# Six dense blocks instead of four in pass 1 of a graph network, and 20 instead of 22 in passes 2 and 3

## The chip, the cores and the metric

The kernel runs on one core of a Trainium2 chip. A core has five engines that run their own instruction queues beside each other: TensorE (PE), VectorE (DVE), ScalarE (ACT), GpSimd (POOL) and SyncE (SP, which here only issues transfers). The metric is the device time of one execution in microseconds (us); times are medians of several runs.

## The reference

A stack of four graph layers over 6250 nodes of 256 features and 106250 edges (50000 drawn pairs in both directions and a loop on each node, sorted by destination). Each layer's result is added to its input and normalised:

```python
x = _layernorm(x + _L0_gnn_ref(x, edge_index, weight, attn_l, attn_r))
x = _layernorm(x + _L1_gnn_ref(x, W, edge_index))
x = _layernorm(x + _L2_gnn_ref(x, edge_index, edge_weight, W1, b1, W2, b2))
x = _layernorm(x + _L3_gnn_ref(x, W, edge_index))
```

Layer 0 is an attention layer that needs the features of the first 6250 edges only. Layer 1 projects (`h = x @ W`) and sums, for each destination, the rows `h[src]` scaled by the two degrees. Layer 2 does such a step twice, with a weight on each edge and a ReLU after it. Layer 3 is again a sum without weights, in the other direction. So the heavy part is four sums over 106250 edges, each of rows of 256 floats: "passes" 1 to 4 of the kernel (1: layer 1; 2 and 3: the two steps of layer 2; 4: layer 3).

## The kernel before

The nodes lie in 49 blocks of 128 (`NBK`). The edges that end in one block are laid out as 18 chunks of 128 edges (`NC`). A pass sums a block in one of two ways.

*Sparse.* For each chunk, POOL gathers the 128 source rows from a table in HBM into one of seven slots `Gs` (line 2785, `NG` = 7), VectorE makes a 128 x 128 one-hot matrix of the destinations (`M`, line 1690, in pass 1; `Mr`, line 1694, in passes 2 and 3), and PE multiplies the two and adds into the block's bank (lines 2654 and 2656). In passes 2 and 3 the rows carry weights and are split in a high and a low part: ScalarE scales the rows (line 2179, `R`), VectorE makes the low part (line 1701), and one multiply of 512 columns takes both. `R` is a ring of 5 in pass 2 and 7 in pass 3, `Mr` one of 8 and 10 (`RINGS`, `HOTS`). The wait of a gather for its slot is for the multiply (pass 1) or the low part (passes 2 and 3) seven chunks earlier. The passes hand out their work by chunk: after each sparse chunk PE does what a list has due there.

*Dense.* The adjacency of the whole block, 49 tiles of 128 x 128, is multiplied with the projected rows, which lie in SBUF (`H`): 49 "units". Passes 2 and 3 do this for the last `ND` = 22 blocks with the weighted adjacency `aw`, which SP loads from HBM, seven units in one transfer of 448 KB (line 2810); a unit is line 2606, f32, which PE runs as two matmuls. The units stand between the sparse chunks of the same pass, as `dense_of` spreads them: 22 x 49 units over 27 x 18 = 486 chunks. Pass 1 does it for the blocks in `D1`, with counts in place of weights (`unit1`, line 2584). Their sum builds up in one bank, `PT`, so the units of one such block must end before the next one's counts begin; `spread_units` lays them over the chunks in between. Pass 1 has 45 sparse blocks, 810 chunks.

The adjacency is itself built in pass 1, beside the sums, one block after the other in the order `BORDER`, at a pace that is set in sparse chunks (`pace`): a block that is weighted later gets 17.9 parts, one of `D1` 14.4, a plain one 11.5. For a weighted block PE does six small matmuls at each of 26 positions (line 2556), with ScalarE and VectorE splitting the weights (lines 2234, 1886); for a block of `D1` it counts (lines 2538, 2542) and ScalarE takes the counts out and casts them (2252, 2258); for a plain one it makes the pairs that pass 4 needs, as for all (2527). SP stores the weighted tiles.

```python
work = [17.9 if b >= NBW else 14.4 if b in D1 else 11.5 for b in BORDER]
...
first, last = ([PACE[BORDER.index(b) + n] for b in D1] for n in (0, 1))
room = min(y - x for x, y in zip(last, first[1:])) - 24
return [[int(x + 4 + u * room / NBK) for u in range(NBK)] for x in last]
```

Pass 0 (layer 0) lies ahead of this, and pass 4 behind it; neither has sparse or dense blocks of these kinds.

Of the kernel before, what the change touches and what calls it, by code (L numbers as in the profile page):

```python
# [6 lines left out]
F32R = mybir.dt.float32r  # L7
# [8 lines left out]
P = 128  # L16
# [7 lines left out]
NK = NBK * NC  # L24
NPR = 25
NPOS = NPR + 1
ND = {2: 22, 3: 22}
NB0 = {p: NBK - n for p, n in ND.items()}
DN0 = {2: 0, 3: ND[2] * 7, 4: (ND[2] + ND[3]) * 7}
NDW = max(ND.values())  # L30
NBW = NBK - NDW
D1 = [1, 7, 13, 19]
GB1 = [b for b in range(NBK) if b not in D1]
G1 = {b: n for n, b in enumerate(GB1)}
PW = {b: i for i, b in enumerate([*range(NBW, NBK), *D1])}
NC1 = 13
# [30 lines left out]
CAST_PARTS = [(0, 3), (3, 5), (5, 7)]  # L67
KEYS_AT = 11
NAW, NR = 4, 3
RINGS, HOTS = {2: 5, 3: 7}, {2: 8, 3: 10}  # L70
ROWS_BEFORE, HOTS_BEFORE, SUMS_LATER = {2: 3, 3: 4}, {1: HOT_AHEAD, 2: 2, 3: 3}, {2: 3, 3: 4}
CLOSE_BY = 24
FILL_C = 1
# [196 lines left out]
def chunks_of(p):  # L270

    return (len(GB1) if p == 1 else NB0[p]) * NC


def dense_of(p, k):

    return min(ND[p] * NBK, LEAD[p] + k * (ND[p] * NBK - LEAD[p]) // (chunks_of(p) - SLACK[p]))

# [17 lines left out]
def pace():  # L296

    work = [17.9 if b >= NBW else 14.4 if b in D1 else 11.5 for b in BORDER]
    scale = (chunks_of(1) - FIRST_PAIR - LAST_PAIR) / sum(work)
# [22 lines left out]
def spread_units():  # L322

    first, last = ([PACE[BORDER.index(b) + n] for b in D1] for n in (0, 1))
    room = min(y - x for x, y in zip(last, first[1:])) - 24
# [6 lines left out]
def complete(p):  # L332

    if p == 1:
        return sorted([(NC * (n + 1), b) for n, b in enumerate(GB1)] + [(ks[-1] + 1, b) for ks, b in zip(UNITS1, D1)])
    done = [(NC * (b + 1), b) for b in range(chunks_of(p) // NC)]
# [9 lines left out]
def follow_pass(p):  # L346
# [4 lines left out]
    for k, b in complete(p):  # L351
# [12 lines left out]
        elif p == 1:  # L364
            for at_, name in ((0, "wsum"), (0, "wmask"), (0, "wdeg"), (0, "sum"), (1, "stat"), (2, "aggr"), (3, "vpe"), (5, "newton0"),
                              (6, "newton1"), (7, "newton2"), (8, "newton3"), (9, "nmr"), (9, "d2")):
                if name != "wsum" or b in D1:
                    V_.append((k + at_, (name, b)))
# [166 lines left out]
def head_steps():  # L535
# [3 lines left out]
    end = chunks_of(3)  # L539
    k0 = min(k for k in range(end) if dense_of(3, k) >= ND[3] * NBK) + 2  # L540
    there = {b: d + 1 for d, (kind, b) in FOLLOW[3][1] if kind == "table"}
# [304 lines left out]
def program(nc, a, out):  # L846
# [6 lines left out]
    with ExitStack() as ctx:  # L853
# [8 lines left out]
        def tiles(stack):  # L862
            return lambda n, s, d=F32: stack.enter_context(nc.sbuf_tensor(n, s, d))
# [3 lines left out]
        sb = tiles(whole)  # L867
# [17 lines left out]
        sb = tiles(last)  # L885
# [8 lines left out]
        sb = tiles(passes)  # L894
        H = sb("H", [P, NBK, D])
        rows4 = ExitStack()
        sb = tiles(rows4)
# [4 lines left out]
        sb = tiles(early)  # L902
# [23 lines left out]
        sb = tiles(late)  # L926
# [5 lines left out]
        sb = tiles(passes)  # L932
# [46 lines left out]
        Mr = [sb(f"Mr{i}", [P, P], F32R) for i in range(NM)]  # L979


        def hots_behind(name, dtype):

            edges = ExitStack()
            t_ = tiles(edges)(name, [P, NBK, NC], dtype)
            edges.close()
            sb(f"{name}_kept", [P, NBW, NC], dtype)
            Mr.extend([sb(f"Mr{len(Mr) + i}", [P, P], F32R) for i in range(3)])
            sb(f"{name}_rest", [P, 16])
            return t_  # L990

        idx = hots_behind("idx", U32)
        dlo = sb("dlo", [P, NBK, NC])
        wD = hots_behind("wD", F32)
        iot, ident, ones = sb("iot", [P, P]), sb("ident", [P, P]), sb("ones", [P, P])
        pid = sb("pid", [P, 1])
# [22 lines left out]
        sb = tiles(fourth)  # L1019
        key4, idx4 = sb("key4", [P, NMP, 2, SELF + 1]), sb("idx4", [P, NMP, 2, NCOL + NOWN], U32)  # L1020
        degrees_ = ExitStack()
        sb = tiles(degrees_)
# [7 lines left out]
        sb = tiles(fourth)  # L1030
# [4 lines left out]
        sb = tiles(passes)  # L1035
# [1317 lines left out]
        def tensor(e):  # L2353
# [235 lines left out]
            def unit(p, u):  # L2589
# [5 lines left out]
                if s_ == 0:  # L2595
                    if d >= 2:
                        w.wait_ge(s_v, at["bias", b - 2] if p == 3 else at["sum", 2, b - 2])
                    elif p == 3:
                        w.wait_ge(s_v, at["sum", 2, NBK - 2 + (d - ND[2]) % 2])
                    else:  # L2600
# [404 lines left out]
```

## Time and profile before

| | us |
|---|---|
| median of 3 runs | 3673.53 (3672.85 to 3682.44) |
| the profiled execution | 3679.73, of which 3677.8 are its span |
| pass 0 | 0 to 255 of the span |
| pass 1 | 255 to 1558 |
| pass 2 | 1558 to 2360 |
| pass 3 | 2360 to 3108 |
| pass 4 | 3108 to 3678 |
| busy over the span | PE 3175.1 (86%), VectorE 2375.4 (65%), POOL 2320.6 (63%), ScalarE 1724.3 (47%) |

The profile is of one execution; its time is 6.2 us above the median of the runs. Its rows name an engine, the line of the program, the operation, and the tiles as out<-in. Times of a stage are read from rows of that stage. The idle time ahead of an instruction is given with what ended it; "issue" means that nothing in the profile ended it, and "remote" that the releaser is not known. PE's busy times are modelled at their ends.

### The profile page before, as it was taken

The page shows a single profiled execution, that of the slowest core. Times are in us where ns is not written, and L with a number is a line of the kernel's source. Part 1 is how long each engine was busy: PE and PEld are TensorE (multiplying, and loading weights), DVE is VectorE, ACT ScalarE, POOL GpSimd, SP SyncE. Part 2 cuts the span into 40 slices and gives each one's busy share as a digit, 9 for nine tenths or more (in the row PEclk, how much of TensorE's full clock was granted, in tenths as well). Part 3 has the DMA queues.
Part 4 walks back from the last instruction along what each step waited for, and adds up shares of the span by engine and source line. Part 5 has one row for each costly group of instructions (what it writes and reads, how often), then busy time and mean ns, then how long its engine had stood idle before and what let it go on. Part 6 is the DMA issues. An engine that isn't in the chain of part 4 may idle for free.

```text
span 3677.8 us, 57876 instructions
## 1 busy us (share of the span) xinstructions
PE 3175.1 (86%) x18573; PEld 2535.7 (69%) x18573; DVE 2375.4 (65%) x8643; ACT 1724.3 (47%) x4617; POOL 2320.6 (63%) x2251
## 2 busy tenths in 40 slices
PE   6887887888888888788998989889989989989998
PEld 5666666766666666577777777777777777767676
DVE  5766776777777777556666666455555556566666
ACT  2556555656656656523333333333433335344444
POOL 5636666766666666656666666566666665566663
PEclk8989999999999999899999999999999999999999
DMA  5346665666666666865655656566656666656564
GB/s 175 101 145 190 199 199 180 210 191 199 202 187 204 192 192 206 258 187 178 181 182 179 190 181 184 166 188 187 199 185 196 191 189 213 235 184 203 189 194 130
DMA packets 329904, 693.19 MB, mean 188 GB/s; under 512 B 64598, under 2 KB 169500, under 8 KB 328698
## 3 DMA queue, kind: packets, MB, share of 16 engines
q1 hardware_dynamic: 215102, 392.17, 32.2%
q0 software_dynamic: 105680, 289.13, 27.4%
q10 hardware_dynamic: 8812, 8.11, 0.7%
q8 instruction: 152, 2.49, 0.3%
q14 instruction: 158, 1.29, 0.1%
HBM read 511.23 MB, written 177.95 MB: 187 GB/s over the span
## 4 chain that ended last, share of the span: by engine, by line
PE 70%; DVE 12%; issue 7%; another core or an unknown queue 5%; ACT 3%; DMA 2%; POOL 1%; ACTq 0%; SPq 0%; DVEq 0%
PE PS L2606 24%; PE PS L2711 9%; PE PS L2654 7%; PE PS L2656 6%; PE PS L2556 4%; PE PS L2391 3%; PE PS L2696 3%; PE PS L2527 3%; PE PS L2392 2%; PE PS L2584 2%; DVE soh L1882 1%; DVE M L1690 1%; PE PS L2364 1%; DVE doh L1881 1%
## 5 line engine op out<-in xcount | busy, mean ns | idle before, releaser
L2785 POOL DMA_INDIRECT Gs<-T,idx x1782 | 1869.7, 1049 | 990.3 <-issue 342.9
L2606 PE MATMUL PS<-H,aw 128*128 128x256 f32 x4312 | 1142.0, 390 | 51.1 <-issue 42.6
L2606 PEld LDWEIGHTS PS<-H,aw 128*128 128x128 f32 x4312 | 827.1, 195 | 199.3 <-issue 76.2
L2179 ACT ACTIVATE R<-Gs,wD 128x256 fp32r<-128x256 f32 x972 | 467.0, 504 | 925.8 <-PE PS L2656 463.8
L1701 DVE SCALAR_TENSOR_TENSOR R<-Gs,wD,R 128x256 fp32r<-128x256 f32 x972 | 467.4, 481 | 613.9 <-ACT R L2179 308.0
L2656 PE MATMUL PS<-R,Mr 128*128 128x512 f32 x972 | 570.3, 588 | 27.8 <-issue 14.4
L2654 PE MATMUL PS<-Gs,M 128*128 128x257 f32 x1620 | 544.4, 421 | 15.1 <-issue 5.6
L2799 POOL DMA_INDIRECT G<-T,idx x312 | 323.1, 1036 | 224.2 <-DVE Mr L2014 65.3
L2711 PE MATMUL PS<-HH,cr 128*128 128x512 f32 x1617 | 439.5, 399 | 3.3 <-DVE cr L1971 3.0
L2711 PEld LDWEIGHTS PS<-HH,cr 128*128 128x128 f32 x1617 | 309.4, 192 | 73.8 <-DVE cr L1971 4.2
L2556 PEld LDWEIGHTS PS<-wdoh,soh 128*128 128x128 bf16 x3432 | 241.0, 100 | 169.7 <-issue 58.8
L2556 PE MATMUL PS<-wdoh,soh 128*128 128x128 bf16 x3432 | 288.5, 226 | 76.3 <-issue 25.5
L2246 ACT CAST atp<-PS 128x512 bf16<-128x512 f32 (+1 forms) x441 | 246.6, 564 | 176.7 <-PE PS L2527 107.7
L2527 PE MATMUL PS<-soh,doh 128*128 128x256 bf16 x931 | 229.5, 286 | 94.9 <-issue 23.6
L2654 PEld LDWEIGHTS PS<-Gs,M 128*128 128x128 f32 x1620 | 280.8, 204 | 40.8 <-issue 14.3
L1690 DVE TENSOR_SCALAR M<-iot,dlo 128x128 f32<-128x128 f32 x810 | 233.0, 290 | 88.7 <-PE PS L2654 65.3
L1694 DVE TENSOR_SCALAR Mr<-iot,dlo 128x128 fp32r<-128x128 f32 x972 | 287.8, 297 | 0.0
L2328 ACT CAST R<-G 128x256 fp32r<-128x256 f32 x312 | 123.8, 404 | 258.5 <-PE PS L2696 198.6
L1882 DVE TENSOR_TENSOR soh<-iob,clf 128x512 bf16<-128x512 bf16 (+1 forms) x591 | 240.3, 407 | 0.0
L2656 PEld LDWEIGHTS PS<-R,Mr 128*128 128x128 f32 x972 | 189.3, 195 | 66.7 <-issue 22.1
L2265 ACT COPY awp<-PS 128x512 f32<-128x512 f32 (+1 forms) x286 | 162.3, 570 | 141.9 <-PE PS L2556 90.4
L1881 DVE TENSOR_TENSOR doh<-irepD,clb 128x256 bf16<-128x256 bf16 (+1 forms) x591 | 168.9, 286 | 76.8 <-remote 23.8
(337 smaller groups left out, 4632.6 us busy)
## 6 DMA issues: line engine op xcount, KB each, us to landing
aw<-AW SPq DMA_DIRECT2D x308, 448.0 KB
AW<-awp SPq DMA_DIRECT2D x264, 256.0 KB
AT<-atp SPq DMA_DIRECT2D x392, 128.0 KB
br<-AT SPq DMA_DIRECT2D x56, 896.0 KB
Gs<-T,idx POOLq DMA_INDIRECT x1782
AT<-atf SPq DMA_DIRECT2D x49, 256.0 KB
T<-H SPq DMA_DIRECT2D x96, 128.0 KB
cr<-AT SPq DMA_DIRECT2D x7, 1024.0 KB
```

The lines of the kernel that those rows point to most:

```text
L1694: ins = e.tensor_scalar(Mr[hot][:, :], iot[:, :], dlo[:, b, c:c + 1], None, ALU.is_equal)
L1701: done(e.scalar_tensor_tensor(out=both[:, D:2 * D], in0=G[slot][:, 0:D], scalar=wD[:, b, c:c + 1], in1=both[:, 0:D].bitcast(F32), op0=ALU. ...
L1882: done(e.tensor_tensor(twos(soh[n_ % NB][:, 0:g, :]), twos(iob[:, :].unsqueeze(1).to_broadcast([P, g, D])), clf[j][:, j0:j0 + g, :].unsque ...
L2179: e.activation(R[at_][:, 0:D], G[slot][:, 0:D], ACT.Copy, scale=wD[:, k // NC, k % NC:k % NC + 1]).then_inc(s_rw, 1)
L2527: ins = e.matmul(ps, d_, s_, start=j != own + 1, stop=True)
L2556: ins = e.matmul(ps[:, h * P:(h + 1) * P], soh[n_ % NB][:, q, h * P:(h + 1) * P], wdoh[n_ % NB][:, t, :, q], start=j != own + 1 and h == 0 ...
L2606: ins = e.matmul(ps, aw[n_ % NAW][:, s_ % 7, :], rows_in(p)[:, s_, :], start=s_ == 0, stop=s_ == NBK - 1)
L2654: e.matmul(ps, M[m % NM1][:, :], G[slot][:, 0:D + 1], start=c == 0, stop=c == NC - 1).then_inc(s_mm, 1)
L2656: e.matmul(ps, Mr[HOTS_AT[m][0]][:, :], R[ROWS_AT[m][0]][:, :], start=c == 0, stop=c == NC - 1).then_inc(s_mm, 1)
L2711: ins = e.matmul(bank4(s)[:, :], cr[(j + 1) % 2][:, bb, (s % 4) * P:(s % 4 + 1) * P], HH[:, :, b, :], start=b == 0, stop=b == NBK - 1)
L2785: e.indirect_dma_start(G[slot][:, 0:D], None, TAB[p][0:N, :], bass.IndirectOffsetOnAxis(ap=idx[:, block_of(p, k), k % NC:k % NC + 1], axis ...
L2799: e.indirect_dma_start(G4[:, n_ % NG4, :], None, TAB[4][0:N, :], bass.IndirectOffsetOnAxis(ap=idx4[:, s_ // 2, s_ % 2, c:c + 1], axis=0)). ...
```

## The change

`D1` has six blocks instead of four, and `ND` is 20 instead of 22 in both passes. So pass 1 has 43 sparse blocks (774 chunks) and 294 units instead of 45 (810) and 196; passes 2 and 3 have 29 sparse blocks (522 chunks) and 980 units each instead of 27 (486) and 1078; 20 blocks are built with weights instead of 22, six with counts instead of four, and 23 plain ones as before. The ring of one-hots in pass 3 has eight places instead of ten, as the indices and weights of two more sparse blocks are kept in SBUF in their place.

```diff
-ND = {2: 22, 3: 22}
+ND = {2: 20, 3: 20}
...
-D1 = [1, 7, 13, 19]
+D1 = [1, 5, 9, 13, 17, 21]
...
-RINGS, HOTS = {2: 5, 3: 7}, {2: 8, 3: 10}
+RINGS, HOTS = {2: 5, 3: 7}, {2: 8, 3: 8}
...
-            Mr.extend([sb(f"Mr{len(Mr) + i}", [P, P], F32R) for i in range(3)])
-            sb(f"{name}_rest", [P, 16])
+            Mr.extend([sb(f"Mr{len(Mr) + i}", [P, P], F32R) for i in range(2)])
+            sb(f"{name}_rest", [P, 104])
```

On PE in pass 1, where the first counted block's units begin, a unit (2584) stood ahead of every second or third sparse chunk (2654), with the builds of a weighted block (2556), of the pairs (2527) and of the permutation (2513) between them. Before:

```order
L2584 MATMUL PS<-H,cf 128x256
L2654 MATMUL PS<-Gs,M 128x257
L2556 MATMUL PS<-wdoh,soh 128x128 x6
L2527 MATMUL PS<-soh,doh 128x256 x2
L2513 MATMUL PS<-OHP,S 128x52 x2
L2364 MATMUL PS<-ident,X 128x128
L2365 MATMUL PS<-ident,X 128x128
L2654 MATMUL PS<-Gs,M 128x257
L2556 MATMUL PS<-wdoh,soh 128x128 x12
```

and at the same place now:

```order
L2584 MATMUL PS<-H,cf 128x256
L2654 MATMUL PS<-Gs,M 128x257
L2556 MATMUL PS<-wdoh,soh 128x128 x12
L2527 MATMUL PS<-soh,doh 128x256
L2584 MATMUL PS<-H,cf 128x256
L2654 MATMUL PS<-Gs,M 128x257
L2556 MATMUL PS<-wdoh,soh 128x128 x6
L2527 MATMUL PS<-soh,doh 128x256
L2513 MATMUL PS<-OHP,S 128x52 x2
L2584 MATMUL PS<-H,cf 128x256
```

The 49 units of a block lay over 138 chunks (the first block's over chunks 58 to 195); now they lie over 51 (57 to 107), one ahead of each chunk, and the next chunks have none until the next counted block is built.

On PE in pass 3, in the middle, two units (2606) or three stood between two sparse multiplies (2656). Before:

```order
L2656 MATMUL PS<-R,Mr 128x512
L2606 MATMUL PS<-H,aw 128x256 x2
L2656 MATMUL PS<-R,Mr 128x512
L2364 MATMUL PS<-ident,X 128x128
L2365 MATMUL PS<-ident,X 128x128
L2606 MATMUL PS<-H,aw 128x256 x3
L2656 MATMUL PS<-R,Mr 128x512
```

and now two, or one:

```order
L2656 MATMUL PS<-R,Mr 128x512
L2606 MATMUL PS<-H,aw 128x256 x2
L2656 MATMUL PS<-R,Mr 128x512
L2606 MATMUL PS<-H,aw 128x256
L2656 MATMUL PS<-R,Mr 128x512
L2606 MATMUL PS<-H,aw 128x256 x2
```

A chunk had 2.2 units on the mean, and has 1.9; each pass has 36 chunks more.

## Rows read from the trace of the kernel before

**Rows 1.** Windows by stage: window, length, busy us (instructions) of PE, PEld, DVE, ACT, POOL

```profile
255.00:1558.00 1303.00, 1076.58 (x8585) 831.46 (x8585) 938.69 (x3862) 778.77 (x2413) 864.04 (x803) 0.93 0.65 199
1558.00:2360.00 802.00, 723.22 (x3829) 586.81 (x3829) 487.41 (x1668) 278.50 (x637) 513.93 (x487) 0.96 0.60 182
2360.00:3108.00 748.00, 672.62 (x2918) 559.30 (x2918) 425.59 (x1560) 296.67 (x711) 486.42 (x486) 0.95 0.61 190
```

**Rows 2.** Instructions by line, pass 2 from its second gather: busy, mean ns, idle before

```profile
L2785 POOL DMA_INDIRECT Gs<-T,idx x485 | 511.5, 1055 | 250.9 <-issue 83.6 <-DVE Mr L1694 61.0 <-DVE R L1701 54.6
...
L2179 ACT ACTIVATE R<-Gs,wD 128x256 fp32r<-128x256 f32 x486 | 234.7, 504 | 492.1 <-PE PS L2656 240.5 <-DMA Gs<-T,idx 117.1 <-remote 106.9
L1701 DVE SCALAR_TENSOR_TENSOR R<-Gs,wD,R 128x256 fp32r<-128x256 f32 x486 | 233.9, 481 | 293.3 <-ACT R L2179 167.4 <-issue 124.4
L1694 DVE TENSOR_SCALAR Mr<-iot,dlo 128x128 fp32r<-128x128 f32 x485 | 147.9, 306 | 0.0
```

**Rows 3.** Instructions by line, pass 3 from its second gather

```profile
L2785 POOL DMA_INDIRECT Gs<-T,idx x485 | 485.5, 1001 | 251.8 <-issue 97.0 <-DVE Mr L1694 92.6 <-DVE R L1701 23.5
```

**Rows 4.** Timeline of POOL in pass 2: start, length, instruction, idle before

```profile
2319.03 0.94 POOL L2785 DMA_INDIRECT Gs<-T,idx  x1 [0.30 <-issue]
2320.28 0.95 POOL L2785 DMA_INDIRECT Gs<-T,idx  x1 [0.30 <-issue]
...
2330.99 0.95 POOL L2785 DMA_INDIRECT Gs<-T,idx  x1 [3.50 <-DVE R L1701]
```

**Rows 5.** Timeline of PE, same stretch (two matmuls are a unit)

```profile
2320.22 1.46 PE L2606 MATMUL PS<-H,aw 128*128 128x256 f32 x6
...
2324.39 0.59 PE L2656 MATMUL PS<-R,Mr 128*128 128x512 f32 x1
2324.81 1.03 PE L2606 MATMUL PS<-H,aw 128*128 128x256 f32 x4
2325.49 0.58 PE L2656 MATMUL PS<-R,Mr 128*128 128x512 f32 x1
...
2326.58 0.58 PE L2656 MATMUL PS<-R,Mr 128*128 128x512 f32 x1
2330.95 1.19 PE L2391 MATMUL PS<-Wt,xT 128*128 128x256 f32 x2 [3.79 <-ACT H L2091]
```

**Rows 6.** Timelines of ScalarE and VectorE, same stretch

```profile
2329.54 0.91 ACT L2179 ACTIVATE R<-Gs,wD 128x256 fp32r<-128x256 f32 x2 [4.81 <-remote]
...
2329.65 0.48 DVE L1655 SCALAR_TENSOR_TENSOR hb<-PS,d,hb 128x256 f32<-128x256 f32 x1 [4.79 <-remote]
```

**Rows 7.** Timeline of POOL: first long wait in pass 2, last in pass 3

```profile
1613.09 0.96 POOL L2785 DMA_INDIRECT Gs<-T,idx  x1 [2.52 <-issue]
...
3082.13 1.22 POOL L2785 DMA_INDIRECT Gs<-T,idx  x1 [2.89 <-DVE Mr L1694]
```

**Rows 8.** Instructions by line, pass 1

```profile
L2785 POOL DMA_INDIRECT Gs<-T,idx x803 | 864.0, 1076 | 434.4 <-PE PS L2654 226.3 <-issue 160.5 <-remote 47.6
...
L2556 PE MATMUL PS<-wdoh,soh 128*128 128x128 bf16 x3432 | 288.5, 226 | 76.3 <-issue 25.5 <-ACT wdoh L2234 19.9 <-DVE M L1690 5.4
...
L2542 PE MATMUL PS<-doh,soh 128*128 128x128 bf16 x208 | 25.7, 227 | 4.6 <-ACT counts L2252 2.0 <-ACT atp L2246 1.4 <-issue 1.1
L2538 PE MATMUL PS<-clb,doh 128*128 128x3 bf16 x104 | 17.2, 173 | 0.0
```

**Rows 9.** Busy time, windows by built block: weighted, plain, counted, weighted; all 49

```profile
282.90:318.40 35.50, 26.80 (x242) 20.72 (x242) 26.25 (x107) 22.38 (x70) 22.50 (x22) 0.90 0.67 206
...
1130.20:1147.30 17.10, 13.52 (x115) 10.92 (x113) 13.10 (x59) 8.93 (x31) 12.63 (x11) 1.00 0.69 212
...
1181.60:1207.20 25.60, 19.80 (x197) 15.26 (x194) 18.79 (x78) 15.53 (x49) 15.77 (x17) 1.00 0.66 199
...
1494.70:1528.20 33.50, 24.95 (x216) 19.28 (x216) 23.16 (x92) 21.72 (x59) 24.53 (x22) 0.95 0.78 240
...
sum 1279.70, PE 1060.83 PEld 820.91 DVE 929.73 ACT 774.32 POOL 855.09; mean PE 21.65 PEld 16.75 DVE 18.97 ACT 15.80 POOL 17.45
```

## The prediction

> **What bounds the kernel now.** I read the busy times by stage first, then in each stage who waits for whom, then the timeline of one long wait.
>
> In passes 2 and 3 PE has work for 90% of the time [rows 1], which alone would make PE the bound. The gathers tell something else. From the second gather of a pass on, POOL takes 1.055 us for each in pass 2 and 1.001 us in pass 3, with 250.9 and 251.8 us of idle time before them [rows 2, 3]. Between two gathers that wait for nothing POOL needs 0.30 us [rows 4]; over 485 gathers that is 145.5 us. What is left, 105.4 and 106.3 us, is the time in which POOL is held back. A gather's own interval is thus 1.355 us in pass 2 and 1.301 us in pass 3, and the gathers with these intervals fill 657 and 631 us, of 762 and 737 us with all their waits. POOL is held 14% of the time and PE is idle 10% of it: both are nearly full, and what each loses is lost together.
>
> It is lost in few places. 32 gathers of pass 2 and 33 of pass 3 wait over 1.8 us; the rows show the first of pass 2 and the last of pass 3 [rows 7]. They come every 20 to 25 us, and wait 93.9 and 93.3 us in all, 84.3 and 83.4 us beyond their own 0.30. [Rows 4 to 6] show one. POOL fills the seven slots from 2319.03 on, a gather every 1.25 us, and then stands until 2330.99, since the oldest row is not lowered [rows 4]. PE has gone on to a multiply at 2326.58 with the rows that lie ready, and takes up work at 2330.95 [rows 5]. ScalarE, which must scale the next row, and VectorE, which must take a finished sum out of PSUM, have waited 4.8 us, and go on together, at 2329.54 and 2329.65 [rows 6]. What holds them the rows don't name; that two engines which wait for PE go on at one moment speaks for news of PE's work that came late.
>
> Pass 1 has PE busy for 83%, VectorE 72%, POOL 66% [rows 1]. Its time goes with the blocks of the adjacency that it builds: of the 49 windows from one block's start to the next's, the 22 weighted ones average 34.9 us (the first and the last are shown), the 23 plain ones 18.1, the 4 counted ones (D1) 23.9 (one of each is shown), and all are 1279.7 [rows 9].
>
> **Passes 2 and 3.** Each loses two dense blocks, 98 units, and gains 36 sparse chunks.
> PE: three units take 1.46 us and two 1.03, so a unit is 0.43; a chunk with two units is 1.10 us from multiply to multiply, so its own part is 0.24 [rows 5]. 36 x 0.24 - 98 x 0.43 = -33.5 us a pass, if PE alone decided.
> POOL: 36 more intervals are 36 x 1.355 = +48.8 and 36 x 1.301 = +46.8, if POOL is held back for as long as now. If it were held no more, they would be -56.6 and -59.5; PE's -33.5 ends that first. So a pass changes by something between -33.5 and +49.
> What decides is how much of the 105 us of holding goes. Between long waits PE will be faster than POOL: its -33.5 us on a pass with 7% more chunks is 0.15 us less for each, 2.4 us over the 16 chunks from one long wait to the next. At a long wait this helps only so far as slots are still occupied that a faster PE would have cleared; a slot is taken for two to three intervals even when nobody waits, while its row arrives and is lowered. Over pass 2 ScalarE waits 240.5 us for PE's multiplies and 117.1 us for arriving rows [rows 2], so PE does hold rows back more often than not. I take one slot, one interval of 1.25 us [rows 4], as gained in each of the 32 and 33 long waits: -40 and -41. Of the small waits (105.4 - 84.3 = 21.1, and 22.9) I take half as gone, -11 each. The sums are +48.8 - 40 - 11 = -2 and +46.8 - 41 - 11 = -5.
>
> VectorE and ScalarE get 36 more one-hots, lowerings and scalings a pass, 0.31, 0.48 and 0.50 us each, and stand idle for 293 and 492 us of pass 2 ahead of just these [rows 2]: hidden, at most 36 x 0.79 = 28 us if VectorE were the bound. SP issues 14 fewer loads of 448 KB in each pass. Eight one-hots in pass 3: the one-hot of chunk k + 3 then waits for the multiply of chunk k - 5, and its row, in a ring of seven, already waits for a later one, k - 4 or k - 3. Nothing waits longer; if it did, it would show as VectorE waiting for PE ahead of line 1694.
>
> The Trainium skill ("SBUF — State Buffer", section "SBUF: two separate sides") says that VectorE in its two-port mode shuts GpSimd out, so that it cannot write the descriptors of a gather. Each added chunk brings one more one-hot of 0.31 us; by that rule in full a gather's interval would be 0.95 + 0.30 + 0.31 us and the 36 would cost 56 us. The trace bears out at most a third of it, since the mean gather is 1.055 us in pass 2 and 1.001 in pass 3 against 0.95 undisturbed [rows 2 to 4].
>
> **Pass 1.** Two weighted blocks become counted ones: 20 x 34.9 + 23 x 18.1 + 6 x 23.9 = 1257.7, or -22. That holds if 98 more units (line 2584) and 36 fewer chunks change nothing. By PE's prices alone, 36 chunks fewer are at 0.43 (two matmuls, as a unit) -15; 2 x 26 positions of six weighted matmuls, 288.5/3432 = 0.084 us each, -26; 52 counted positions of 0.25 to 0.41 us (25.7 us over 104, and 17.2 for a three-column product beside each) +13 to +21; 98 units of 0.43 +42 [rows 5, 8]. That is +14 to +22. If gathers alone paced it, 36 x (1.076 + 0.30) = -50; but POOL's largest wait there is for PE, 226.3 us [rows 8], so -50 is the far end only. The units no longer stand ahead of every second or third chunk but of every one, in six bursts of some 51 chunks. PE is idle 3.6 us in the plain window shown, and a burst puts some 11.6 units there, 5.0 us; in the last weighted one 8.6 us are idle and 13.8 units are 5.9 us [rows 9]. Some of the idle time takes units, some is waiting that they lengthen. I let two fifths of the 42 us be paid, 17 us: -22 + 17 = -5.
>
> Passes 0 and 4 get no other instruction.
>
> **Sum.** -5 - 2 - 5 = -12 us. The profiled execution took 3679.73 us (span 3677.8), so 3668; the median of the runs lies 6.2 us below it, so 3662. I count 0.3%, 11 us, as no change: about what a measurement of this kernel can tell.
>
> **The rivals.**
> - *PE's relief comes through in full* in passes 2 and 3: -33.5 each, with -5 in pass 1 -72; 3602. For it: PE's 90%, and ScalarE's waits for PE. Against it: POOL would have to run 522 gathers with some 24 us of holding where it has 105 now.
> - *The long waits stay what they are and POOL pays for every gather*; this is the slower side. Only the small waits go: 48.8 - 21.1 and 46.8 - 22.9, with -5 in pass 1 +47; 3720. It decides from the point where less than half of the holding goes. For it: some 420 of the 486 gathers of a pass follow at 0.30 us, as those shown [rows 4], and the long waits come by time, about as many in either pass. Against it: ScalarE's waits for PE. The Trainium skill ("Perfetto Trace Analysis", section "What 'DMA-bound' means") counts the issuing engine as the bound where its track is solid DMA slices; by that rule POOL, 657 of 762 us, paces pass 2, and the trace agrees for the stretches between long waits.
> - *The bursts cost PE's full price* in pass 1: +22 there instead of -5, +15 in all; 3689.
> - *Units are free in pass 1*: -22 there, -29 in all; 3645.
>
> **Chances.** My forecast 0.40, PE's relief in full 0.15, POOL pays 0.20, dear bursts 0.13, free units 0.12. Around each I see some 18 us of spread. So faster by over 0.3%: half of mine, 0.15, 0.10 of free units and a little of dear bursts, 0.46; slower: 0.20, half of dear bursts, a little of mine, 0.31; the same 0.23. The range from 3602 to 3722 leaves out half of the first rival and some of the second; the forecast's own range is 3637 to 3687.
>
> **What would show it.** In passes 2 and 3 the gathers' mean stays near 1.05 and 1.00 us, and the idle time before them, beyond 0.30 each, falls from 105 to about 55 us, still in some 30 long waits, each some 1.25 us shorter; ScalarE waits more for arriving rows and less for PE. If the 105 stay, POOL pays; if they fall to 24, PE's relief comes through. In pass 1 plain windows with units grow to 19 or so, and weighted ones stay near 35. I am wrong if the long waits change their number, which I cannot derive, or if a gather grows dearer.

## The result, and the profile after

The changed kernel takes 3722.23 us (median; 3711.43 to 3734.14, 9 runs) against 3676.84 us (3665.34 to 3682.44, 10 runs) for the kernel before on the same chip: a ratio of 1.0128, 95% interval 1.0108 to 1.0148. It is slower by 1.3%. The prediction was 3662, faster. The profiled execution took 3723.63 us, its span is 3721.6, 43.8 more than before.

The windows by stage of the changed kernel (columns as in [rows 1]; here passes 1, 2 and 3 end at 1511, 2354 and 3152):

```profile
255.00:1511.00 1256.00, 1062.95 (x8538) 828.85 (x8539) 920.54 (x3791) 772.47 (x2364) 818.71 (x766) 0.95 0.64 197
1511.00:2354.00 843.00, 725.43 (x3679) 572.75 (x3678) 512.38 (x1750) 294.40 (x674) 550.60 (x523) 0.92 0.57 171
2354.00:3152.00 798.00, 673.14 (x2750) 543.37 (x2749) 447.56 (x1632) 313.29 (x746) 520.73 (x522) 0.91 0.57 175
```

For passes 2 and 3, the windows from the first gather to the end of the last, with the gathers alone; first those of before, then the changed kernel's:

```profile
1571.70:2342.30 770.60, 512.40 (x486) 0.96 0.60 183
2362.20:3100.40 738.20, 486.36 (x486) 0.95 0.61 190
```

```profile
1524.30:2340.30 816.00, 549.08 (x522) 0.92 0.57 171
2355.80:3143.90 788.10, 520.73 (x522) 0.90 0.57 176
```

Pass 2 grew by 45.4 us and pass 3 by 49.9. Pass 1, from its first gather to the first of pass 2, shrank by 44 (1327.3 to 1283.1). The rest (pass 0, the gap between passes 2 and 3, pass 4) is -7. So two large moves of opposite sign lie behind the 43.8, and the prediction had -7 and -5 in their places.

The gathers by line, as [rows 2, 3, 8], with ScalarE's scaling in pass 2 (first pass 2, then pass 3, then pass 1):

```profile
L2785 POOL DMA_INDIRECT Gs<-T,idx x521 | 548.1, 1052 | 258.2 <-issue 92.4 <-DVE Mr L1694 75.6 <-DVE R L1701 45.4
...
L2179 ACT ACTIVATE R<-Gs,wD 128x256 fp32r<-128x256 f32 x522 | 251.2, 504 | 523.0 <-PE PS L2656 209.2 <-DMA Gs<-T,idx 138.3 <-remote 121.9
...
L2785 POOL DMA_INDIRECT Gs<-T,idx x521 | 519.8, 998 | 267.3 <-issue 108.8 <-DVE Mr L1694 97.1 <-DVE R L1701 36.3
...
L2785 POOL DMA_INDIRECT Gs<-T,idx x766 | 818.7, 1069 | 434.0 <-PE PS L2654 244.2 <-issue 149.8 <-remote 40.0
```

With 0.30 us for each of the 521 gathers (156.3), POOL is held for 101.9 us in pass 2 and 111.0 in pass 3: before it was 105.4 and 106.3. So the holding stayed nearly the same in sum: it neither fell with PE's work nor grew with the gathers. And 36 more gathers cost about their full interval, 36 x 1.355 and 36 x 1.301 of the prediction's own working: 48.8 and 46.8 us. PE's busy time did not fall with its work either: 723.2 and 672.6 us in the stages of passes 2 and 3 before, 725.4 and 673.1 now, while its granted clock went from 0.96 to 0.92 and from 0.95 to 0.91. The long waits are 27 and 34 (32 and 33 before), 74.5 and 89.8 us beyond their 0.30. One of them in pass 2: POOL, then ScalarE, then the multiply whose end frees the place for ScalarE's row at 1872.32 (the one of five chunks earlier, as `R` has five places):

```profile
1869.01 0.95 POOL L2785 DMA_INDIRECT Gs<-T,idx  x1 [0.30 <-issue]
1873.62 0.95 POOL L2785 DMA_INDIRECT Gs<-T,idx  x1 [3.66 <-DVE R L1701]
...
1867.27 0.51 ACT L2179 ACTIVATE R<-Gs,wD 128x256 fp32r<-128x256 f32 x1 [2.42 <-remote]
1872.32 2.10 ACT L2179 ACTIVATE R<-Gs,wD 128x256 fp32r<-128x256 f32 x5 [4.54 <-PE PS L2656]
...
1861.31 0.58 PE L2656 MATMUL PS<-R,Mr 128*128 128x512 f32 x1
```

It looks as in [rows 4, 6]: the slots fill, ScalarE waits 4.5 us for PE's multiplies, and goes on 2.4 us after the last gather has ended. The multiply that it needs had ended at 1861.89 by PE's row. The semaphore records of the trace, which the rows above don't print, show the news of it as late: no update of the multiplies' semaphore stands between 1867.19 and 1872.23, and then five come within 0.34 us, the first just ahead of the scaling. So it is in most of the long waits of passes 2 and 3: in 60 of the 61 no such update is recorded from 3.0 to 0.2 us before ScalarE goes on, and in 39 of the 61 three to seven come within 0.6 us around that moment. (A part of the updates is missing from the record.)

In pass 1 I cut both traces at the starts of the blocks' first chunks. The 22 weighted windows averaged 35.1 us, and the 20 that are left 34.5; the 23 plain ones 18.0 and 17.1; the counted ones 25.1 (4) and 26.1 (6). All 49: 1285.6 before and 1240.5 now. Windows with units in them are longer than those without: of the changed kernel's plain ones 12 with 10.7 units average 18.2 us and 11 without any 16.0; of the weighted ones 12 with 13.8 units 35.0 and 8 without any 33.9. Three windows of the changed kernel (weighted, plain, counted) and the whole stretch:

```profile
276.10:310.80 34.70, 25.74 (x241) 20.26 (x242) 25.32 (x98) 22.30 (x69) 21.40 (x22) 0.90 0.63 198
310.80:337.80 27.00, 20.50 (x181) 15.61 (x179) 18.35 (x76) 16.10 (x46) 15.83 (x16) 0.94 0.54 172
1139.00:1155.70 16.70, 13.70 (x89) 9.93 (x87) 11.31 (x53) 8.55 (x32) 10.03 (x11) 0.90 0.66 202
...
260.60:1501.10 1240.50, 1053.48 (x8511) 821.98 (x8512) 915.24 (x3771) 769.87 (x2357) 813.01 (x761) 0.95 0.65 198
```

### The profile page after: what moved, and what is told of

Its sections match the earlier page's. It is cut to its first block, busy times and chain, and to the rows that moved or that the text cites. A ratio compares the mean times of both kernels' runs of the same rounds, so it can differ in the third digit from the quotient of the medians.

```text
span 3721.6 us, 57298 instructions
## 1 busy us (share of the span) xinstructions
PE 3163.5 (85%) x18221; PEld 2506.2 (67%) x18221; DVE 2409.7 (65%) x8731; ACT 1751.7 (47%) x4651; POOL 2343.4 (63%) x2287
## 4 chain that ended last, share of the span: by engine, by line
PE 65%; DVE 13%; issue 9%; another core or an unknown queue 5%; ACT 4%; DMA 3%; POOL 1%; ACTq 0%; SPq 0%; DVEq 0%
PE PS L2606 19%; PE PS L2711 9%; PE PS L2654 7%; PE PS L2656 6%; PE PS L2556 4%; PE PS L2584 3%; PE PS L2391 3%; PE PS L2527 3%; PE PS L2696 3%; PE PS L2392 2%; DMA Gs<-T,idx 2%; DVE R L1701 1%; DVE soh L1882 1%; ACT R L2179 1%
## 5 line engine op out<-in xcount | busy, mean ns | idle before, releaser
L2785 POOL DMA_INDIRECT Gs<-T,idx x1818 | 1896.4, 1043 | 1008.9 <-issue 353.7
L2606 PE MATMUL PS<-H,aw 128*128 128x256 f32 x3920 | 1109.9, 402 | 77.2 <-issue 69.8
L2179 ACT ACTIVATE R<-Gs,wD 128x256 fp32r<-128x256 f32 x1044 | 499.8, 504 | 988.6 <-PE PS L2656 392.7
L1701 DVE SCALAR_TENSOR_TENSOR R<-Gs,wD,R 128x256 fp32r<-128x256 f32 x1044 | 501.9, 481 | 660.2 <-issue 331.3
L2606 PEld LDWEIGHTS PS<-H,aw 128*128 128x128 f32 x3920 | 773.4, 201 | 221.7 <-issue 105.8
L2656 PE MATMUL PS<-R,Mr 128*128 128x512 f32 x1044 | 625.1, 601 | 46.2 <-issue 25.7
L2654 PE MATMUL PS<-Gs,M 128*128 128x257 f32 x1548 | 507.3, 412 | 10.7 <-DMA Gs<-T,idx 4.3
L2556 PEld LDWEIGHTS PS<-wdoh,soh 128*128 128x128 bf16 x3120 | 213.7, 99 | 141.7 <-issue 37.6
L2556 PE MATMUL PS<-wdoh,soh 128*128 128x128 bf16 x3120 | 255.9, 224 | 60.7 <-issue 16.2
L2656 PEld LDWEIGHTS PS<-R,Mr 128*128 128x128 f32 x1044 | 209.9, 201 | 109.9 <-issue 39.3
```

The costliest lines, as they stand in the source:

```text
L1701: done(e.scalar_tensor_tensor(out=both[:, D:2 * D], in0=G[slot][:, 0:D], scalar=wD[:, b, c:c + 1], in1=both[:, 0:D].bitcast(F32), op0=ALU. ...
L2179: e.activation(R[at_][:, 0:D], G[slot][:, 0:D], ACT.Copy, scale=wD[:, k // NC, k % NC:k % NC + 1]).then_inc(s_rw, 1)
L2556: ins = e.matmul(ps[:, h * P:(h + 1) * P], soh[n_ % NB][:, q, h * P:(h + 1) * P], wdoh[n_ % NB][:, t, :, q], start=j != own + 1 and h == 0 ...
L2606: ins = e.matmul(ps, aw[n_ % NAW][:, s_ % 7, :], rows_in(p)[:, s_, :], start=s_ == 0, stop=s_ == NBK - 1)
L2654: e.matmul(ps, M[m % NM1][:, :], G[slot][:, 0:D + 1], start=c == 0, stop=c == NC - 1).then_inc(s_mm, 1)
L2656: e.matmul(ps, Mr[HOTS_AT[m][0]][:, :], R[ROWS_AT[m][0]][:, :], start=c == 0, stop=c == NC - 1).then_inc(s_mm, 1)
```

## The experiments

Theory G: the gathers pace all three passes, a chunk costs its interval, and the time for which POOL is held does not answer to PE's load. Its rivals are told in the expectations. The rival that comes up most, theory B, has the built blocks set pass 1. The runs came from more than one chip; the kernel before took 3633, 3630 and 3631 us in the first three groups and 3667 in the last, so stages are compared among the first three, where the changed kernel was run again too. Stages are read from one trace of each kernel: one and the same pass 1 took from 1254 to 1284 us in four of them. "Held" is the idle time before the gathers less 0.30 us for each.

**The parts of the change.** Six counted blocks alone:

```diff
-D1 = [1, 7, 13, 19]
+D1 = [1, 5, 9, 13, 17, 21]
```

> The kernel before with six counted blocks in pass 1 and ND left at 22. Theory G (gathers pace every pass: a chunk costs POOL's interval, whatever PE has): pass 1 loses 36 intervals of 1.37 us, -45 to -49 us, passes 2 and 3 stay at 771 and 738 us; in all some 3630 us. Theory B (the built blocks set pass 1): two plain blocks become counted ones, +16, and the other blocks shrink with the chunks, -27; some -11 us in pass 1, 3665 in all. My prediction's price for 98 more units (17 us) would give +6 on top of B.

3601.75 us, ratio 0.9907 (0.9877 to 0.9938): faster by 0.9%. ND = 20 with four counted blocks (the changed kernel with `D1` as before; the table `payw` keeps its size of 26 blocks):

```diff
-D1 = [1, 5, 9, 13, 17, 21]
+D1 = [1, 7, 13, 19]
...
-payw = sb("payw", [P, len(PW), 3, NC], BF16)
+payw = sb("payw", [P, 26, 3, NC], BF16)
```

> The changed kernel with D1 back at four blocks (810 chunks in pass 1), 20 dense blocks in passes 2 and 3, and SBUF addresses as in the changed kernel. Theory G (gathers pace, holding stays): pass 1 as in the kernel before, passes 2 and 3 +45 and +50 us against it; ratio 1.025. Theory B (blocks set pass 1): the two weighted blocks fewer give back 34 us in pass 1; ratio 1.016.

3708.74 us, ratio 1.0234 (1.0193 to 1.0274). And the shorter ring of one-hots alone:

```diff
-RINGS, HOTS = {2: 5, 3: 7}, {2: 8, 3: 10}
+RINGS, HOTS = {2: 5, 3: 7}, {2: 8, 3: 8}
```

> The kernel before with the ring of one-hots in pass 3 cut from ten to eight, nothing else. My reading: no wait gets longer, pass 3 stays at 738 us within 5 us and VectorE waits for PE ahead of line 1694 no more than before. Rival: the shorter ring is part of pass 3's +50 us; then pass 3 grows by 10 us or more.

3635.07 us in one run, beside 3633.12. Windows of passes 1, 2 and 3, each from its first gather (columns as in [rows 1]); first of the kernel with the shorter ring, whose passes 1 and 2 are those of before, then of the six blocks, then of ND = 20:

```profile
246.10:1558.00 1311.90, 1078.20 (x8657) 835.22 (x8656) 943.48 (x3887) 783.04 (x2420) 876.29 (x810) 0.94 0.65 200
1558.00:2318.00 760.00, 692.73 (x3714) 564.91 (x3713) 481.39 (x1647) 274.07 (x623) 514.89 (x487) 0.96 0.61 186
2336.30:3066.80 730.50, 663.70 (x2879) 549.17 (x2878) 419.22 (x1534) 290.41 (x693) 482.20 (x486) 0.96 0.61 192
```

```profile
244.60:1516.10 1271.50, 1090.60 (x8937) 861.04 (x8938) 939.98 (x3868) 803.65 (x2464) 842.93 (x774) 0.95 0.65 202
1516.10:2272.80 756.70, 688.17 (x3719) 561.68 (x3717) 481.07 (x1647) 273.22 (x624) 514.96 (x487) 0.97 0.61 187
2290.80:3023.60 732.80, 663.07 (x2881) 550.51 (x2880) 418.22 (x1539) 292.89 (x700) 484.31 (x486) 0.96 0.61 192
```

```profile
240.50:1537.10 1296.60, 1069.14 (x8345) 817.21 (x8344) 927.96 (x3847) 754.56 (x2338) 873.86 (x810) 0.94 0.64 197
1537.10:2344.40 807.30, 693.41 (x3565) 551.60 (x3564) 504.28 (x1727) 292.10 (x662) 553.74 (x523) 0.92 0.58 173
2360.60:3134.60 774.00, 659.39 (x2713) 531.68 (x2712) 441.53 (x1608) 309.68 (x734) 517.64 (x522) 0.92 0.58 179
```

The ring costs nothing in pass 3: 730.5 us, where the six blocks' kernel, with ten one-hots, takes 732.8. The six blocks give 40 us in pass 1 of their trace, which is of the quickest of four runs, and 31 us in the medians of the whole kernel: nearer G's 45 to 49 than B's 11, and less than either end of G. ND = 20 costs 47 and 43 us in passes 2 and 3, and gives 15 in pass 1, between G's 0 and B's 34. The two parts add up to the change: 0.9907 x 1.0234 = 1.0139, beside 1.0128.

**Units in pass 1.** Eight counted blocks, and the changed kernel without half of its units in pass 1:

```diff
-D1 = [1, 7, 13, 19]
+D1 = [1, 4, 7, 10, 13, 16, 19, 22]
```

> The kernel before with eight counted blocks in pass 1 (738 chunks, 392 units) and ND left at 22. Theory G: pass 1 loses 72 intervals, 99 us at most; six blocks gave 40 of 49, so some 75 to 80 us, ratio 0.979. If PE or the built blocks stop it: 196 more units of 0.43 us and four more counted blocks (+32 us) eat it, pass 1 no lower than with six, ratio 0.99.

```diff
+                if u % 4 in (1, 2):
+                    return
                 ins = e.matmul(PT[:, 0:D], cf[n_ % 2][:, u % 4 * P:(u % 4 + 1) * P], H[:, u, :], start=False, stop=u == NBK - 1,
```

> The changed kernel without 24 of the 49 units of each of the six counted blocks in pass 1 (their sums lack those sources). Theory G: pass 1 stays within 10 us of the changed kernel's 1283 us from first gather to first gather of pass 2. If the bursts cost PE's price: -144 x 0.43 = -62 us.

Pass 1 of the eight blocks, then of half the units:

```profile
242.50:1527.10 1284.60, 1119.70 (x9218) 901.60 (x9219) 943.08 (x3848) 834.46 (x2509) 782.06 (x739) 0.95 0.64 197
```

```profile
241.60:1490.40 1248.80, 1033.69 (x8338) 796.74 (x8339) 924.22 (x3828) 774.58 (x2382) 838.52 (x775) 0.93 0.65 201
```

Eight blocks take 3602.85 us, ratio 0.9918 (0.9892 to 0.9943), no better than six: pass 1 is 27 us below before's, where six gave 40. G's line, 75 to 80, ends there, with PE busy for 87%. Without half of the units pass 1 is 1248.8. The same pass 1 with all units took 1254.2, 1266.6, 1267.0 and 1283.7 us in four kernels of these groups: 5 to 35 us more, 19 on the mean. So 144 units cost something like a third of PE's 62 us, and one trace can't say it closer. G's forecast, that they cost nothing beyond 10 us, isn't borne out by that mean.

**PE's load in passes 2 and 3.** The changed kernel without 21 of the 49 units of each dense block:

```diff
+                if s_ % 2 and s_ % 7 < 6:
+                    return
                 ins = e.matmul(ps, aw[n_ % NAW][:, s_ % 7, :], rows_in(p)[:, s_, :], start=s_ == 0, stop=s_ == NBK - 1)
```

> The changed kernel without 21 of the 49 units of each dense block in passes 2 and 3 (so these sums lack those sources); all gathers, loads and waits stay. PE loses 420 x 0.43 = 181 us of work in each pass. Theory G with holding that comes by time: passes 2 and 3 stay at 816 and 788 us within 10 us, long waits still some 27 and 34. If the long waits come with PE's units, they fall by two fifths, and each pass by 30 to 45 us. Theory PE (PE's load decides): a pass falls to POOL's own 707 and 679 us, -109 each.

And the changed kernel again:

> The changed kernel itself, so that its stages stand beside those of the other runs of this chip: 1.0128 of the kernel before, pass 1 near 1254 us from its first gather to pass 2's, passes 2 and 3 near 806 and 780.

It took 3696.91 us in one run, beside 3630.72 (1.018). Passes 2 and 3 of half the units, then of the changed kernel:

```profile
1497.30:2297.00 799.70, 567.54 (x2716) 411.95 (x2717) 502.32 (x1718) 288.58 (x658) 552.45 (x523) 0.82 0.57 174
2313.60:3080.80 767.20, 529.27 (x1893) 393.50 (x1892) 443.26 (x1608) 309.89 (x734) 523.94 (x522) 0.83 0.57 180
```

```profile
1525.00:2330.70 805.70, 688.38 (x3548) 545.98 (x3547) 503.00 (x1718) 290.84 (x659) 550.68 (x523) 0.92 0.58 173
2350.30:3130.30 780.00, 664.18 (x2717) 531.26 (x2716) 441.28 (x1608) 308.67 (x731) 523.19 (x522) 0.92 0.58 178
```

The gathers of the same passes (line 2787 where half the units are left out):

```profile
L2787 POOL DMA_INDIRECT Gs<-T,idx x521 | 550.0, 1056 | 242.4 <-issue 93.8 <-DVE Mr L1694 60.1 <-DVE big L1711 44.5
L2787 POOL DMA_INDIRECT Gs<-T,idx x521 | 523.0, 1004 | 243.3 <-issue 114.0 <-DVE Mr L1694 52.7 <-DVE R L1701 37.3
L2785 POOL DMA_INDIRECT Gs<-T,idx x521 | 548.2, 1052 | 247.9 <-issue 96.0 <-DVE Mr L1694 71.0 <-DVE R L1701 48.0
L2785 POOL DMA_INDIRECT Gs<-T,idx x521 | 522.3, 1002 | 256.8 <-issue 101.1 <-DVE Mr L1694 73.5 <-DVE R L1701 50.8
```

By the prediction's price PE had 181 us of work less in each pass. Its busy time fell by 121 and 135 us, as its granted clock fell from 0.92 to 0.82 and 0.83, so PE stood idle for some 235 us of each pass, and the passes lost 6 and 13 us. POOL is held for 86 and 87 us, with 92 and 101 beside it. This is G in passes 2 and 3, and it is the step that failed in one run: PE's relief hardly reaches the gathers.

**The gathers.** Half of the rows of each gather, in passes 1 to 3 (the other half of each chunk is summed from old rows):

```diff
-                    e.indirect_dma_start(G[slot][:, 0:D], None, TAB[p][0:N, :],
-                                         bass.IndirectOffsetOnAxis(ap=idx[:, block_of(p, k), k % NC:k % NC + 1], axis=0)).then_inc(s_g[slot], 16)
+                    e.indirect_dma_start(G[slot][0:64, 0:D], None, TAB[p][0:N, :],
+                                         bass.IndirectOffsetOnAxis(ap=idx[0:64, block_of(p, k), k % NC:k % NC + 1], axis=0)).then_inc(s_g[slot], 16)
```

> The changed kernel with only the first 64 of the 128 rows of each chunk gathered in passes 1 to 3 (so half of the edges of the sparse blocks are summed from old rows); everything else stays. Theory G: a gather's interval falls (to about 0.8 us if it goes by rows), and with it passes 2 and 3, by 100 us or more each, down to where PE stops them (some 630 to 700 us); pass 1 falls by 100 us or more too, as long as PE's 83% allow. If POOL is not the pace, passes change by less than 20 us.

```profile
1708.43 0.90 POOL L2785 DMA_INDIRECT Gs<-T,idx  x1 [0.30 <-issue]
```

A gather of 64 rows takes 0.90 us instead of 0.95, so this told nothing of the pace (passes 2 and 3: 802 and 784 us; 806 and 781 in the kernel with half the units of pass 1, on the same chip); it told that POOL's price is by the instruction. POOL was held for 109 and 131 us here and 94 and 107 there, so the holding does not go by the bytes that the gathers bring. So whole gathers were left out, those of every fourth chunk of passes 2 and 3 (which is summed from the rows that lie in the slot), in the changed kernel and in the one before; the function `left_out` and the count of the slots' semaphores are not shown:

```diff
...
+                    if left_out(pass_gather(p, k)):
+                        continue
                     slot_free(w, pass_gather(p, k))
```

> The changed kernel without the gather of every fourth chunk of passes 2 and 3 (those chunks are summed from the rows that lie in the slot); all other work of the chunk stays. POOL has 392 instead of 522 gathers, its own time falls from 707 and 679 us to 531 and 510. Theory G: both passes fall until PE stops them, to some 735 and 705 us, -70 each. If POOL is not the pace, they stay within 15 us of 806 and 780, which the unchanged passes took on this chip.

> The kernel before with the same left out: 365 instead of 486 gathers a pass. Theory G: POOL and PE are nearly equal there, so a pass falls less than in the changed kernel, by 10 to 40 us from 758 and 731; the changed kernel's passes without these gathers then lie below these ones by up to PE's 33.5 us each. If POOL is not the pace, nothing changes, and the changed kernel stays 45 us above in each pass.

Passes 2 and 3, the changed kernel's (3356.64 us in all) and then those of before (3424.9):

```profile
1513.20:2152.30 639.10, 625.55 (x3548) 520.05 (x3548) 498.77 (x1718) 293.56 (x659) 429.11 (x393) 0.99 0.64 192
2172.10:2782.00 609.90, 590.49 (x2708) 502.83 (x2706) 432.78 (x1599) 300.98 (x727) 394.85 (x391) 1.00 0.65 199
```

```profile
1548.40:2204.40 656.00, 651.42 (x3707) 548.11 (x3706) 485.23 (x1644) 286.07 (x623) 369.07 (x366) 1.00 0.64 191
2224.30:2848.90 624.60, 621.54 (x2867) 535.18 (x2866) 430.88 (x1524) 301.94 (x690) 355.73 (x364) 1.00 0.66 199
```

(The windows of pass 3 end 1.2 and 1.5 us ahead of the last gather's end.) 130 gathers fewer take 167 and 169 us off the changed kernel's passes, 1.28 and 1.30 us for each, though PE does the same. Here PE is the pace at last, 97% busy or more; and here the prediction's PE term shows: its busy time is 26 and 31 us lower with 20 dense blocks (-33.5 forecast), and the passes are 17 and 15 us shorter. Both expectations had put PE's floor too high, at 690 to 750 us. The same work of PE takes 625.6 us of busy time here and 688.4 with all gathers; the granted clock is 0.99 here and 0.92 there.

**What holds POOL.** If the long waits came and ended at times of their own, fewer slots would make each longer. Slots are left empty by a gather's wait for a later row (here six in use; five with `m + 2`, four with `m + 3`):

```diff
-                w.wait_ge(s_v, at["low", m])
+                w.wait_ge(s_v, at["low", m + 1])
```

> The changed kernel with each gather of passes 2 and 3 waiting for the row one later, so that six of the seven slots are in flight. If the long waits come from outside the gathers and end at a time of their own, POOL stands one interval longer in each: some 28 x 1.3 = 36 us more a pass, and further short waits. If a slot is gained or lost without effect (the holding goes by the rows' latency alone), less than 10 us a pass.

> The changed kernel with five of the seven slots in flight in passes 2 and 3. If POOL's stop ends the silence of PE's news: long waits stay near 2.6 us each, their news still 1.4 us after the last gather's end, the silence before it about 2.7 us shorter than with seven slots, passes within 15 us of the changed kernel's. If silences end at times of their own: two intervals, 2.7 us, more in each of some 28 long waits, +75 us a pass.

> The changed kernel with four slots in flight. A row needs 3.3 to 4.6 us from its gather's issue to its scaling and is lowered a microsecond later, four intervals are 5.4 us: many short waits are to come whatever the cause. If POOL's stop ends the silence, long waits become fewer, as POOL stops often, and a pass grows by some 20 to 60 us by short waits. If silences end at times of their own, +110 us a pass from the long waits alone.

3683.22 us with six (3696.91 with seven in the same group); 3718.61 and 3722.11 with five and four, in a group where the kernel before took 3666.64. The gathers of pass 2 with six, five and four slots:

```profile
L2785 POOL DMA_INDIRECT Gs<-T,idx x521 | 546.9, 1050 | 257.9 <-DVE Mr L1694 90.3 <-issue 84.8 <-DVE R L1701 39.8
```

```profile
L2785 POOL DMA_INDIRECT Gs<-T,idx x521 | 537.4, 1031 | 268.4 <-DVE Mr L1694 91.7 <-issue 90.1 <-DVE R L1701 54.9
```

```profile
L2785 POOL DMA_INDIRECT Gs<-T,idx x521 | 532.9, 1023 | 272.8 <-issue 101.5 <-DVE Mr L1694 98.6 <-DVE R L1701 33.1
```

POOL is held for 102, 112 and 116 us in pass 2 and 105, 114 and 122 in pass 3; with seven it was 92 to 102 and 101 to 111. Waits that end at their own time would have given some 36, 75 and 110 us more. What they gave is 4 to 10 us for each slot less. Over all long waits of passes 2 and 3, POOL's idle time is 3.0 us on the mean with seven slots (61 waits), 2.9 with six (58), 3.0 with five (55) and 2.7 with four (45), and the next scaling starts 1.6, 1.5, 1.6 and 1.4 us after the last gather's end. POOL may stop three gathers sooner, and the wait still ends as long after its stop. One wait with four slots, POOL and then ScalarE and PE:

```profile
1696.50 0.94 POOL L2785 DMA_INDIRECT Gs<-T,idx  x1 [0.30 <-issue]
1700.75 1.14 POOL L2785 DMA_INDIRECT Gs<-T,idx  x1 [3.31 <-DVE Mr L1694]
...
1699.45 0.91 ACT L2179 ACTIVATE R<-Gs,wD 128x256 fp32r<-128x256 f32 x2 [4.79 <-remote]
...
1697.07 0.58 PE L2656 MATMUL PS<-R,Mr 128*128 128x512 f32 x1
```

PE multiplies on while ScalarE stands for 4.8 us; the last gather ends at 1697.44, and ScalarE goes on 2.0 us later. A planned stop was tried as a cure:

```diff
-                w.wait_ge(s_v, at["low", m])
+                w.wait_ge(s_v, at["low", m + 4 * (m % 16 == 15)])
```

> The changed kernel, where every sixteenth gather of passes 2 and 3 waits until only three rows are in flight, a planned stop of some 2 us, 33 times a pass. If POOL's stop ends the silence, these stops take the place of the long waits: fewer than half of the long waits at other gathers are left and the pass changes by less than 25 us. If silences come at times of their own, both are paid: +60 us a pass.

3877.34 us: it costs 86 and 63 us a pass against the changed kernel's first trace (901.6 and 851.1 us, where that had 816.0 and 788.1 on a chip that ran the kernel before at 3677, this one at 3667). The 65 planned stops last 4.7 us each, not 2; the long waits at other gathers fall from 57 to 27. Both theories have a part of this: stops do replace long waits, about one for two, and they cost more than they save. At last six slots in the best kernel:

> Six counted blocks in pass 1, 22 dense blocks in passes 2 and 3, six slots in flight in passes 2 and 3. If slots don't matter for the holding: as d1_six, ratio 0.991 to the kernel before, within 0.4%. If each long wait grows by an interval: +80 us, ratio 1.012.

3655.21 us, ratio 0.9951 (0.9925 to 0.9977): faster than before, by half as much as with seven slots. So a slot less may cost something, some 0.4% (the two were run on different chips, and their intervals overlap a little), and not the 80 us of the other theory.

The fastest kernel of these is the one before with six counted blocks and ND left at 22: 0.9907 (0.9877 to 0.9938) of the time before; with eight, at 0.9918, it can't be told from it. More than 22 dense blocks were not run.

## Why the prediction was wrong

- **The step that failed** is "I take one slot ... as gained in each" long wait and "of the small waits I take half as gone": -51 and -52 us of holding in passes 2 and 3. Measured: 105.4 to 101.9 and 106.3 to 111.0, -3.5 and +5. The 36 gathers' +48.8 and +46.8 stood in the working and were right to a few microseconds (+45 and +50); the setoff against them did not exist. half_units shows that even 181 us less of PE's work takes only 6 to 14 us off the holding, and the runs with fewer slots show that a slot is worth some 4 to 10 us of it in a pass, and not the 40 that were counted. The premise that a slot is taken for two to three intervals was low too: in the trace before, the quickest row of pass 2 is lowered 3.8 us after its gather's start, three intervals, and half of the rows take more than 8.8.
- Behind it lay a reading: "POOL is held 14% of the time and PE is idle 10% of it: both are nearly full". PE was not. Its busy time in [rows 1] is no measure of its need: left with fewer gathers, PE does pass 2's work of the kernel before in 651 us of busy time, not the 693 of the kernel with the shorter ring, at a granted clock of 1.00, not 0.96. The Trainium skill ("Perfetto Trace Analysis", section "Identifying the Most-Contended Engine") warns against matmul busy share as a measure of TensorE's nearness to its limit, as pipelined instructions look smaller in the trace. The trace agrees that the share misleads, but here it looked larger than the need, and the measurement decides.
- PE's term, -33.5 us a pass, was right in kind and nearly in size (-26 and -31 of busy time where PE sets the pace), and worth nothing here, as PE was not the pace.
- **Pass 1's -5 was mis-sized**: -44. The forecast is -22 for the blocks and +17 for the units, and puts the 36 chunks fewer at nothing. This term failed: the end that I had called far, 36 intervals (-50), was nearest, and a chunk of pass 1 takes 1.61 us before and 1.63 now, though more units stand between the chunks. How the -44 divides is not shown. By the windows' means the blocks give -20 (two weighted blocks of 35.1 us against two counted ones of 25.1), near the -22 forecast; but with ND = 20 alone, where the same reckoning gives -34, pass 1 fell by 15. The units do cost something: the windows with units are 2.2 and 1.1 us longer than those without, some 13 us for 98 units as an estimate from these and from half_unit1, so the 17 was not far off. With both, some -37 would be left for the chunks. With eight counted blocks 72 chunks fewer gave only 27 us, so the chunks alone do not set pass 1 either, and its cause stays open.
- The rival in which POOL pays for every gather gave 3720 and named what happened in passes 2 and 3, with a chance of 0.20. It came to the measured total by two errors that cancel: it let the small waits go (-21 and -23, they stayed) and had -5 in pass 1. That its total is near is luck.
- Right: a gather's interval stays (1.352 and 1.298 us; 1.355 and 1.301 before); the ring of eight one-hots costs nothing; ScalarE waits less for PE and more for rows (240.5 to 209.2 and 117.1 to 138.3 us in pass 2); long waits still some 30 a pass.
- What stays open is why ScalarE, waiting for a multiply that PE's rows show as done, goes on only after POOL has stopped. That two engines going on together speaks "for news of PE's work that came late", as the prediction had it, is borne out by the semaphore records: the updates come late and in a bunch. The Trainium skill ("Perfetto Trace Analysis", section "Tensor Engine Instruction (MATMUL, LD_WEIGHTS)") says that the end of a matmul in a profile is estimated, and that its semaphore is pushed once PSUM has acknowledged the writes. The trace agrees so far as PE's rows end ahead of the release that they give, by 2.7 to 13.9 us in the 61 long waits of the changed kernel (8.9 at the median); what delays it while gathers are issued, no run here shows.

## What to carry to other kernels

When two engines look full, take work from each in turn before pricing a trade between them: leaving out a quarter of the gathers took 167 and 169 us off a pass, leaving out 181 us of PE's work took 6 and 13. Waits that recur are best kept at their full sum in a forecast until a run shows that another engine's relief shortens them: here they were 105 and 106 us before and 102 and 111 after. A change that moves load between stages is best tried in its parts: here one part alone is 0.9% faster and the other 2.3% slower.

## What the runs showed of the hardware that was not expected

- A gather that POOL issues costs nearly the same for 64 rows as for 128: 0.90 and 0.95 us, and 0.30 us to the next. Fewer gathers is the only saving seen.
- PE's busy time for the same instructions moved from 625.6 to 688.4 us with the gathers beside it, its granted clock from 0.99 to 0.92. With fewer units the clock fell further, to 0.82, and took back a third of the relief: 121 us of busy time for 181 us of work.
- What POOL's long waits wait for comes 1.4 to 1.6 us after its last gather, on the mean, with seven slots and with four. Updates of the multiplies' semaphore then come in a bunch, three to seven within 0.6 us in 39 of 61 waits; in 60 of them none is recorded for 2.8 us before.
